# Half Gram units, another first-load order and layout, and unread matmuls before the last layers of a DLRM tower

## The edit

The row numbers (`ids`) are laid out on the host so that each partition reads one contiguous piece, and `W_top3`, `b_top1` and `b_top2` come as one array, in one transfer. The order of the first loads changes. A Gram unit of 64 products is issued in two halves, with a transpose chunk, a quarter of layer 1 or half a look-up between them; ACT's order follows. Before layer 1 of the last pair PE runs 44 matmuls whose results nobody reads.

```diff
-            ids_of = ids.rearrange("(t p) f -> p t f", p=P)
...
-            sp.dma_start(ids_sb[:, 0:1], ids_of[:, 0:1]).then_inc(ids_landed[0], DMA)
+            sp.dma_start(ids_sb[:, 0:1], ids_p[:, 0:1]).then_inc(ids_landed[0], DMA)
             load_table(0)
             load_ids_wide(0)
             load_table(1)
             load_table(2)
+            sp.dma_start(ids_sb[:, 1:], ids_p[:, 1:]).then_inc(ids_landed[1], DMA)
             load_ids_wide(1)
-            sp.dma_start(ids_sb[:, 1:], ids_of[:, 1:]).then_inc(ids_landed[1], DMA)
             load_table(3)
             load_ids_wide(2)
+            load_table(4)
+            load_ids_wide(3)
             load_dense(0)
-            load_ids_wide(3)
-            load_table(4)
             load_table(5)
+            load_table(6)
             load_ids_wide(4)
-            load_table(6)
             load_table(7)
+            load_table(8)
             load_ids_wide(5)
-            load_table(8)
             load_table(9)
             for k in (KT, KT - 1, 0, 1, 2):
                 sp.dma_start(w1[k], w1_rows[k]).then_inc(weights_landed, DMA)
             load_ids_wide(6)
+            sp.dma_start(vectors[:], small).then_inc(weights_landed, DMA)
             sp.dma_start(w2[:], W2.rearrange("(c p) n -> p c n", p=P)).then_inc(weights_landed, DMA)
-            sp.dma_start(w3[:], W3.rearrange("(c p) o -> p (c o)", p=P), allow_slow_non_contiguous=True).then_inc(weights_landed, DMA)
-            sp.dma_start(bias1[:], b1.rearrange("(c p) -> p c", p=P), allow_slow_non_contiguous=True).then_inc(weights_landed, DMA)
-            sp.dma_start(bias2[:], b2.rearrange("(c p) -> p c", p=P), allow_slow_non_contiguous=True).then_inc(weights_landed, DMA)
...
+                turn(i, 5)                      # ACT
                 if i:
                     relu1(i - 1, 0)
-                turn(i, 5)
                 turn(i, 6)
+                turn(i, 7)
                 if i:
                     relu1(i - 1, 1)
-                turn(i, 7)
...
-            def look_up(i, x):                  # PE
+            def look_up(i, x, part_of=(0, M)):
...
-                for m in range(M):
+                for m in range(*part_of):
...
-            def gram(i, u):
+            def gram(i, u, half):
...
-                for g in range(GROUPS_PER_UNIT):
+                for g in range(half * GROUPS_PER_UNIT // 2, (half + 1) * GROUPS_PER_UNIT // 2):
...
-                gram(i, 0)
+                gram(i, 0, 0)
+                turn(i, 5)
                 if i:
                     layer1(i - 1, 1)
-                turn(i, 5)
+                gram(i, 0, 1)
                 if i:
                     layer1(i - 1, 2)
-                gram(i, 1)
                 turn(i, 6)
+                gram(i, 1, 0)
                 if i:
                     layer1(i - 1, 3)
                 turn(i, 7)
-                if i + 1 < PAIRS:
-                    look_up(i + 1, 0)
-                gram(i, 2)
-                if i + 1 < PAIRS:
-                    look_up(i + 1, 1)
-                gram(i, 3)
+                gram(i, 1, 1)
+                for u in (2, 3):
+                    for half in (0, 1):
+                        if i + 1 < PAIRS:
+                            look_up(i + 1, u - 2, (half * M // 2, (half + 1) * M // 2))
+                        gram(i, u, half)
             for m in range(C2):
                 layer2(PAIRS - 2, m)
             layer3(PAIRS - 2)
+
+            for n in range(IDLE_MATMULS):       # 44
+                nc.tensor.matmul(look_ps[0][:], table_hi[:, 0, n % M, :], onehot[:, 0, n % M, :], start=True, stop=True)
             for c in range(C1):
                 layer1(PAIRS - 1, c)
```

More of the change, by code:

```diff
@@ L17 @@
 STAGINGS = 3
+IDLE_MATMULS = 44
 IDS_BATCH = 2
@@ L29, in slot_blocks, with dlrm_tower @@
     return blocks
-def dlrm_tower(nc, table, dense_t, ids, ids_t, w1_rows, b1, W2, b2, W3, out):
+def dlrm_tower(nc, table, dense_t, ids_p, ids_t, w1_rows, W2, small, out):
     fp32, fp32r, int32 = mybir.dt.float32, mybir.dt.float32r, mybir.dt.int32
     ALU, ACT = mybir.AluOpType, mybir.ActivationFunctionType
-    B, F = ids.shape
+    B, F = out.shape[0], len(table)
     D = dense_t.shape[1]
@@ L46, in dlrm_tower @@
     C1, C2 = N1 // P, N2 // P
-    WEIGHT_DMAS = KT + 1 + 4
+    WEIGHT_DMAS = KT + 1 + 2
     gathered = [f for f in range(F) if f not in ON_CHIP]
@@ L88, in dlrm_tower @@
         w2 = sb("w2", [P, C1, N2])
-        w3 = sb("w3", [P, C2])
-        bias1 = sb("bias1", [P, C1])
-        bias2 = sb("bias2", [P, C2])
+        vectors = sb("vectors", [P, C2 + C1 + C2])
+        w3, bias1, bias2 = vectors[:, 0:C2], vectors[:, C2:C2 + C1], vectors[:, C2 + C1:]
         ident = sb("ident", [P, P])
@@ L475, in _ @@
         def _(pe):
-            def look_up(i, x):
+            def look_up(i, x, part_of=(0, M)):
                 n = i * X + x
[L478 to L482, removed]
-                for m in range(M):
+                if part_of[0] == 0:
+                    if i == 0:
+                        pe.wait_ge(table_lo_ready, x + 1)
+                    pe.wait_ge(onehot_ready, n + 1)
+                    if n >= 2:
+                        pe.wait_ge(looked_moved, n - 1)
+                for m in range(*part_of):
                     for part in (table_hi, table_lo):
@@ L486, in look_up @@
                                                 start=(m == 0 and part is table_hi), stop=(m == M - 1 and part is table_lo))
-                last.then_inc(looked_up, 1)
+                if part_of[1] == M:
+                    last.then_inc(looked_up, 1)
             def turn(i, t):
@@ L496, in turn @@
                 last.then_inc(turned, 1)
-            def gram(i, u):
+            def gram(i, u, half):
                 n = i * UNITS + u
-                if u == 0:
+                if u == 0 and half == 0:
                     pe.wait_ge(looked_moved, (i + 1) * X)
                     pe.wait_ge(dense_placed, i + 1)
-                if u % (UNITS // TILES) == 0:
+                if u % (UNITS // TILES) == 0 and half == 0:
                     pe.wait_ge(turned_moved, i * FILLS + (u // (UNITS // TILES) + 1) * CHUNKS)
-                if n >= 2:
+                if n >= 2 and half == 0:
                     pe.wait_ge(gram_moved, n - 1)
-                for g in range(GROUPS_PER_UNIT):
+                for g in range(half * GROUPS_PER_UNIT // 2, (half + 1) * GROUPS_PER_UNIT // 2):
                     for j in range(4):
@@ L512, in gram @@
                                                 vecs[:, s, :], vecs[:, s, :], start=True, stop=True)
-                last.then_inc(gram_ready, 1)
+                if half:
+                    last.then_inc(gram_ready, 1)
             terms = [(w, d, k) for w, d in ((w1_hi, dots_hi), (w1_lo, dots_hi), (w1_hi, dots_lo))
@@ L605 @@
     nc = bacc.Bacc("TRN2", target_bir_lowering=False, num_devices=1)
-    inputs["ids_t"] = np.asarray(inputs["ids"]).T[list(ON_CHIP)]
+    ids = np.asarray(inputs.pop("ids"))
+    inputs["ids_t"] = ids.T[list(ON_CHIP)]
+    inputs["ids_p"] = ids.reshape(-1, P, ids.shape[1]).transpose(1, 0, 2)
+    inputs["small"] = np.concatenate([np.asarray(inputs.pop(name)).reshape(-1, P).T for name in ("W_top3", "b_top1", "b_top2")], axis=1)
     dense = np.asarray(inputs.pop("r_dense_features"))
@@ L611 @@
     W1 = np.asarray(inputs.pop("W_top1"))
-    B, F = inputs["ids"].shape
+    B, F = ids.shape
     D = dense.shape[1]
@@ L631 @@
     out = nc.dram_tensor("out_y", (B, 1), mybir.dt.float32, kind="ExternalOutput").ap()
-    dlrm_tower(nc, [aps[f"tbl_{f}"] for f in range(F)], aps["dense_t"], aps["ids"], aps["ids_t"],
-               aps["w1_rows"], aps["b_top1"], aps["W_top2"], aps["b_top2"], aps["W_top3"], out)
+    dlrm_tower(nc, [aps[f"tbl_{f}"] for f in range(F)], aps["dense_t"], aps["ids_p"], aps["ids_t"],
+               aps["w1_rows"], aps["W_top2"], aps["small"], out)
     return run_bass_kernel_spmd(nc, [arrays], core_ids=[0]).results[0]["out_y"]
```

## The computation

```python
# B, F, D = 2048, 26, 128; tables of 1,000 to 125,000 rows of 128 floats
e  = stack([tbl_f[ids[:, f]] for f in range(26)], axis=1)       # B x 26 x 128
sd = einsum('bfd,bd->bf', e, dense)
ss = einsum('bfd,bgd->bfg', e, e)
z  = concatenate([dense, sd, ss[:, iu, ju]], axis=1)           # 128 + 26 + 325
h  = concatenate([z, dense], axis=1)                           # B x 607
h  = maximum(h @ W_top1 + b_top1, 0)                           # 512
h  = maximum(h @ W_top2 + b_top2, 0)                           # 256
y  = h @ W_top3                                                # B x 1
```

## Baseline

| | before |
|---|---|
| time, median of 3 runs | 397.65 us |
| the profiled execution, its time / its span | 399.58 us / 397.8 us |
| PE / PEld busy, share of the span | 85% / 78% |
| DVE / ACT / POOL busy | 57% / 43% / 63% |
| chain that ended last: PE / DVE / DMA / issue | 71% / 11% / 8% / 5% |
| mean granted TensorE clock | 0.966 |
| DMA packets / bytes | 40260 / 46.33 MB |
| packets of queue q1 (the hardware queue of most loads) | 25876 |

### One profiled run, no edit

One profiled execution on the slowest core, in us unless ns is written; L12 is line 12 of the kernel. 1 busy time (PEld: TensorE's weight loads), 2 busy tenths in 40 slices (PEclk: granted clock), 3 DMA queues, 4 the chain that ended last, 5 costly groups with the idle time before them and its releaser, 6 DMA issues.

```text
span 397.8 us, 13502 instructions
## 1 busy us (share of the span) xinstructions
PE 339.9 (85%) x6176; PEld 312.0 (78%) x6176; DVE 226.6 (57%) x155; ACT 171.1 (43%) x231; POOL 251.1 (63%) x263
## 2 busy tenths in 40 slices
PE   0747488799979999999999979998999899997565
PEld 0747487689969998989898968897898889896364
DVE  2849673789157943795378615892479436731110
ACT  2336444255514643464355533462346434544021
POOL 5778777777777777777777777777777772000000
PEclk9996879799999999999999999999999999999969
DMA  7987955555337662654276424843286424100300
GB/s 160 222 219 163 298 145 97 150 136 115 82 92 164 119 116 56 193 121 122 56 168 137 112 72 141 144 103 98 57 198 115 113 57 139 43 3 3 110 19 0
DMA packets 40260, 46.33 MB, mean 116 GB/s; under 512 B 21418, under 2 KB 33194, under 8 KB 40204
## 3 DMA queue, kind: packets, MB, share of 16 engines
q1 hardware_dynamic: 25876, 27.29, 30.1%
q0 software_dynamic: 8192, 16.79, 16.7%
q10 hardware_dynamic: 6136, 1.39, 1.7%
HBM read 38.36 MB, written 7.09 MB: 114 GB/s over the span
## 4 chain that ended last, share of the span: by engine, by line
PE 71%; DVE 11%; DMA 8%; issue 5%; ACT 2%; SPq 2%; DVEq 0%
PE look_ps L485 31%; PE gram_ps L511 13%; PE mlp_ps L529 12%; DVE onehot L404 9%; DMA rows<-in_tbl 7%; PE mlp_ps L537 6%; PE turn_ps L495 6%; PE mlp_ps L544 1%; DMA bounce<-products 1%; ACT table_hi L296 1%; ACT vecs L296 1%; SPq L206 1%; DVE table_lo L393 1%; SPq L177 1%; DMA dots<-bounce 0%
## 5 line engine op out<-in xcount | busy, mean ns | idle before, releaser
L275 POOL DMA_INDIRECT rows<-in_tbl,ids_sb x256 | 250.2, 977 | 79.5 <-issue 76.6
L404 DVE TENSOR_TENSOR onehot<-ids_wide,row_ps 125x2048 fp32r<-125x2048 int32 x80 | 180.5, 2283 | 50.3 <-PE look_ps L485 46.7
L485 PE MATMUL look_ps<-onehot,table_hi 125*128 125x256 f32 x640 | 171.0, 303 | 28.4 <-DVE onehot L404 17.9
L485 PE MATMUL look_ps<-onehot,table_lo 125*128 125x256 f32 x640 | 163.9, 293 | 0.3 <-issue 0.3
L485 PEld LDWEIGHTS look_ps<-onehot,table_hi 125*128 125x128 f32 x640 | 129.0, 202 | 35.6 <-issue 30.7
L485 PEld LDWEIGHTS look_ps<-onehot,table_lo 125*128 125x128 f32 x640 | 129.2, 202 | 0.3
L296 ACT ACTIVATE vecs<-look_ps 128x256 f32<-128x256 f32 x80 | 53.7, 696 | 112.7 <-PE look_ps L485 50.2
L296 ACT ACTIVATE vecs<-turn_ps 128x512 f32<-128x512 f32 x64 | 80.5, 1258 | 24.5 <-PE turn_ps L495 24.3
L511 PE MATMUL gram_ps<-vecs 128*27 128x27 f32 x4096 | 54.2, 193 | 13.9 <-issue 9.7
L414 DVE COPY products<-gram_ps 128x432 f32<-128x432 f32 x32 | 19.4, 606 | 79.9 <-PE gram_ps L511 79.9
L511 PEld LDWEIGHTS gram_ps<-vecs 128*27 128x27 f32 x4096 | 44.5, 104 | 24.5 <-issue 15.6
(11 more groups left out here) (28 smaller groups left out, 80.1 us busy)
## 6 DMA issues: line engine op xcount, KB each, us to landing
ids_wide<-in_ids_t SPq DMA_DIRECT2D x40, 256.0 KB
bounce<-products SPq DMA_DIRECT2D x8, 864.0 KB, 4.2
rows<-in_tbl,ids_sb POOLq DMA_INDIRECT x256
rows<-in_tbl SPq DMA_DIRECT2D x6, 448.0 KB
products<-in_tbl SPq DMA_DIRECT2D x4, 448.0 KB
dots<-bounce SPq DMA_DIRECT2D x48, 26.0 KB
dots<-bounce ACTq DMA_DIRECT2D x48, 26.0 KB
dots<-in_dense_t SPq DMA_DIRECT2D x8, 128.0 KB
```

The source lines that it names most:

```text
L275: nc.gpsimd.indirect_dma_start(out=rows[:, buffer, at, :], out_offset=None, in_=table[f], in_offset=bass.IndirectOffsetOnAxis(ap=ids_sb[:, ...
L404: nc.vector.tensor_tensor(onehot[:, x % ONEHOTS], ids_wide[0:TP, w % IDS_BUFFERS, x % IDS_BATCH, :].unsqueeze(1).to_broadcast([TP, M, NS]) ...
L485: last = nc.tensor.matmul(look_ps[x % 2][:], part[:, x, m, :], onehot[:, x % ONEHOTS, m, :], start=(m == 0 and part is table_hi), stop=(m ...
```

## On the chip

Run time went down by 4.2%.

The changed kernel took 380.86 us (median of 4 runs, 378.19 to 383.7) against 397.62 us (4 runs, 396.56 to 399.42) before: a ratio of 0.9575, 95% interval 0.9497 to 0.9653, some 17 us. The profiled execution after took 378.19 us with a span of 376.4 us.

What follows compares the result with a forecast made beforehand. PE was taken to set the pace for most of the run, loads at the start, a chain of small steps at the end. 397.65 - 5 - 4 - 2.5 gave about 386 us, likely range 379 to 392.5.

Steps and rivals of the forecast that it cites:

- Start: Before the first Gram products: contiguous row numbers, earlier tables and fewer element-wise transfers return 5 us of VectorE's 8.1 us waiting.
- Middle: In Gram products and transposes: half units with longer matmuls between them halve the bursts, taking 4 us of 11.6 us PE waiting.
- That late instructions are the cause: In Gram products and transposes: PE's gaps, the longest 2.5 us, read as instructions arriving late, though no row proves it.
- End: Last pair: unread matmuls keep the clock for layer 1, 1.6 us; interleaving shortens the last transpose wait, 0.9 us; together 2.5 us.
- The way to slower: Before last layer 1: unread matmuls last 9.7 us, delay it 3.5 us; start and gaps gain nothing: 401 us; slower, chance 0.03.

## Looking back

### Why the prediction was right, and where it was too small

The main cause of the gain is idle time of TensorE taken away in two places, each worth about as much as the other. With the half Gram units alone the kernel took 391.0 us against 398.8 us, ratio 0.980; with the new layout and order of the first loads alone 391.35 us, ratio 0.982. The unread matmuls add 1.4 us by the trace. 7.9 + 7.3 + 1.4 = 16.6 us, and the whole change brought 0.0425 of 397.6 us, 16.9 us: the parts add up, as closely as intervals of some 2.5 to 3 us either way on each of the first two can tell.

- *Start, forecast 5 us.* It was argued that transfers with small rows hold up the table loads, that VectorE waits for those, and that 5 of 8.1 us of its waiting would come back. By its own measure the term was right: in the changed kernel 2.91 us of that waiting is left. The gain in time came out larger. With the loads changed alone, the first Gram product started at 50.14 us instead of 56.25, 6.1 us earlier, and the kernel took 7.3 us less by the ratio; layer 1 of pair 1 started 5.1 us earlier (90.75 us instead of 95.84). The mechanism held: with the new layout alone the issue of table 3 took 0.77 us instead of 6.61, table 4 landed 3.0 us earlier, the first Gram product started 3.4 us earlier, and the ratio was 0.985. Whether the small rows or the three removed element-wise transfers count for more was not tried. Some of the gain may be given back: the changed order puts the load of the dense features later, and ScalarE, which takes its steps in program order, waits 4.13 us for it (0.36 us before), while table 4 lies ready for 2.3 us. A version with that load put back was not tried. The prediction left out the clock: the 886 matmuls ahead of layer 1 in pair 1 were busy for 64.55 us before, 61.45 with the loads alone and 61.29 after, at a mean granted clock of 0.89, 0.91 and 0.94. How much of the gain in this stretch is that, rather than earlier loads, stays open.
- *Middle, forecast 4 us.* This term was mis-sized. It was argued that PE stops in the Gram stage because instructions arrive late, that half units would halve the bursts, and that, since the number of instructions stays, only 4 of 11.6 us would go. The half units alone brought 7.9 us. In the full change PE's idle time in the six periods between pair 1 and pair 7 fell from 11.3 to 1.9 us and the periods by 9.4 us; in the three other kernels with half units the periods were 6.4 to 6.9 us shorter than before. The four Gram units of pair 0 also ended 3.0 us earlier than with the loads alone (last copy at 65.36 us instead of 68.32, from a like first copy at 52.27 and 52.02), but the mean granted clock in that stretch was 1.00 against 0.80, so this is not put down to the half units. What failed is the step from an unchanged number of instructions to a remaining loss. Nothing was short on average: two of the six periods before already ran in 41.3 and 41.55 us. Only a burst ran ahead of the supply, and a half unit of 0.67 us followed by 1.2 us or more of longer matmuls seldom did: in the six periods the changed kernel has three stops in Gram products, of 0.2 to 0.5 us. Where less stands between the halves, stops can stay: with the half units alone one of 3.56 us came in pair 0, right behind two units with only transposes between their halves.
- *That late instructions are the cause* was only read into the rows. The traces now bear it out: all 72 stops of over 0.15 us with no releaser, after the first 50 us of seven traces, end 2.2 to 2.9 us after the start of the last 16 KB packet of instructions, where a moment picked at random lies in some 12% of cases. A 2.01 us stop stayed where half units still ran back to back, inside a unit whose waits were all met and with no other transfer near it; and it vanished when eight longer matmuls were put between the halves. No record marks the arrival of an instruction, so the link is one of time.
- *End, forecast 2.5 us.* Measured 4.1 us from the last pair's first layer 1 to the end. The 48 matmuls of the last layer 1 took 5.92 us instead of 7.61 on the chain of waits, 1.7 us against 1.6 forecast; without the unread ones they took 7.35 us. The wait for the last transpose fell from 1.45 to 0.61 us, 0.8 us against 0.9 forecast. So both forecast parts held; the other 1.6 us were not forecast and are within the spread of single executions: the gap inside unit 3 went from 2.53 to 2.01 us (2.66 with the half units alone), and 0.9 us came between the last Gram copy and layer 1 (11.40 to 10.48 us, 10.21 with the loads alone), where the products go out and come back and the change does nothing.
- *The way to slower*, unread matmuls at 0.22 us each that hold layer 1 back, did not happen. They ran at 0.12 us each from 356.11 to 361.6 us, and layer 1 began at 361.48, 0.36 us after its inputs were ready at 361.12 (0.14 us before), so they cost it 0.2 us at most.

### What to carry to other kernels

Compare busy time with length, period by period: where equal work takes unequal time and the profile names no releaser, look at how densely the shortest instructions are packed, and spread them among long ones. Before a start is called limited by bytes, look for a transfer with short rows ahead of it in the same queue. A short wait near the end can be worth filling with work nobody reads, if it surely ends before the data come.

### What the runs showed of the hardware

- The 64 matmul records of a half unit and their 64 weight loads pass PE in 0.67 us, 5 ns an instruction. Behind 192 such products in a row PE stopped for 2.0 to 2.7 us in all six kernels without added work there, and the 72 stops of that kind in the seven traces end 2.2 to 2.9 us after the start of a 16 KB packet of instructions. The Trainium skill, page "Runtime: NRT & Kernel Launch", section "Instruction fetch mechanics", says that instructions come in 16 KiB blocks of 256. The trace agrees: 0.80 MB in 49 packets, for 12352 matmuls and weight loads, 252 a packet. The same section of the Trainium skill holds that fetching is hidden, because issuing an instruction takes longer than filling. Here it is not always hidden: the half units, which avoid most of the stops, brought ratio 0.980.
- After 4.0 to 6.2 us of idle PE the first 12 to 24 matmuls of 256 columns took about 0.21 us each and those behind them 0.12 us, in the five kernels without unread matmuls. The granted clock over the first 3 us was 0.50 in one of them, and 1.00 in the changed kernel, where the unread matmuls fill that wait: these are the levels of 1.2 and 2.4 GHz.
